# Cross-attention, first batch: keys split by pieces, loads of the second batch moved, transposes between the first projections

**Profiler page.** The page is one execution under the profiler, slowest core; times in us unless marked ns, Lnnn a source line. Parts: engine busy times, 40 slices in busy tenths (PEclk is TensorE's granted clock), DMA queues, the critical chain, the costliest instruction groups (busy, mean ns, idle before and its releaser), DMA issues.

```text
span 1294.3 us, 22787 instructions
## 1 busy us (share of the span) xinstructions
PE 1257.8 (97%) x8604; PEld 599.4 (46%) x8604; DVE 1087.6 (84%) x1972; ACT 980.7 (76%) x1890; POOL 421.1 (33%) x349
## 2 busy tenths in 40 slices
PE   8997999999999999999999999999999999999987
PEld 6643444445544454444544445444544445444323
DVE  6796888998898978898789988889788988899942
ACT  4355778777787778777787777877788778877885
POOL 5662203633063420825017240453307241021301
PEclk8998999999999999999999999999999999999999
DMA  5666373923737255542828337372464516362100
GB/s 157 166 184 135 92 151 96 182 83 89 153 88 158 84 113 140 112 106 84 153 99 157 115 77 162 83 160 87 99 168 83 118 34 133 119 135 34 34 2 17
DMA packets 49333, 143.66 MB, mean 111 GB/s; under 512 B 13604, under 2 KB 16164, under 8 KB 49220
## 3 DMA queue, kind: packets, MB, share of 16 engines
q1 hardware_dynamic: 34248, 101.94, 35.1%
q0 software_dynamic: 14832, 40.27, 12.3%
q10 hardware_dynamic: 144, 0.00, 0.0%
HBM read 87.84 MB, written 53.35 MB: 109 GB/s over the span
## 4 chain that ended last, share of the span: by engine, by line
PE 87%; DVE 5%; ACT 4%; issue 2%; DMA 1%; POOL 1%; SPq 0%; POOLq 0%; DVEq 0%; ACTq 0%
PE psum L1192 29%; PE psum L1158 27%; PE psum L1064 9%; PE psum L1119 6%; PE psum L1096 6%; DVE mx L913 4%; PE psum L1139 2%; PE psum L1071 2%; PE psum L1085 2%; ACT probs L802 2%; ACT probs L811 2%; PE psum L1126 1%; DMA kparts<-whole 1%; DMA qrys<-qparts 1%; PE psum L1109 1%
## 5 line engine op out<-in xcount | busy, mean ns | idle before, releaser
L913 DVE TENSOR_REDUCE mx<-psum 128x1 f32<-128x512 f32 x1536 | 971.2, 684 | 132.3 <-PE psum L1064 131.9
L802 ACT ACTIVATE probs<-psum 128x512 f32<-128x512 f32 (+1 forms) x1592 | 838.1, 599 | 194.1 <-PE psum L1158 194.1
L1158 PE MATMUL psum<-qrys,keys 50*128 50x512 f32 (+1 forms) x1592 | 549.4, 437 | 5.9 <-ACT probs L802 5.0
L1064 PE MATMUL psum<-keys,qrys 48*128 48x512 f32 x1536 | 530.3, 440 | 10.1 <-DMA qrys<-qparts 5.9
L1158 PEld LDWEIGHTS psum<-qrys,keys 50*128 50x128 f32 (+1 forms) x1592 | 253.6, 182 | 413.9 <-ACT probs L802 377.3
L1192 PE MATMUL psum<-probs,vals 128*17 128x512 f32 (+1 forms) x3328 | 439.0, 599 | 3.5 <-ACT probs L811 1.0
L1064 PEld LDWEIGHTS psum<-keys,qrys 48*128 48x128 f32 x1536 | 242.9, 186 | 30.7 <-issue 9.5
L585 POOL TENSOR_TENSOR high<-whole,zero 128x1604 fp32r<-128x1604 f32 (+1 forms) x22 | 56.1, 2552 | 492.0 <-ACT whole L752 460.4
L1192 PEld LDWEIGHTS psum<-probs,vals 128*17 128x17 f32 (+1 forms) x3328 | 55.2, 95 | 135.9 <-issue 107.5
L614 POOL TENSOR_TENSOR rstd<-mv,eps 128x1 f32<-128x1 f32 x32 | 6.6, 205 | 287.7 <-DVE mv L964 215.4
L1096 PE MATMUL psum<-ctxT,wparts 128*128 128x402 f32 (+1 forms) x384 | 88.4, 366 | 4.0 <-DVE negT L946 3.7
(11 more groups left out here) (103 smaller groups left out, 624.6 us busy)
## 6 DMA issues: line engine op xcount, KB each, us to landing
keys<-kparts SPq DMA_DIRECT2D x62, 401.0 KB, 8.9
vunits<-v_stage SPq DMA_DIRECT2D x8, 1768.0 KB, 6.0
vals<-vunits SPq DMA_DIRECT2D x32, 442.0 KB, 4.9
keys<-kparts SPq DMA_DIRECT2D x62, 200.5 KB, 7.1
kparts<-high POOLq DMA_DIRECT2D x15, 802.0 KB, 8.2
kparts<-whole POOLq DMA_DIRECT2D x15, 802.0 KB, 10.1
ctx_in<-in_ctxT SPq DMA_DIRECT2D x7, 1604.0 KB, 6.8
qrys<-qparts SPq DMA_DIRECT2D x62, 128.0 KB, 9.0
```

What stands on the lines that cost most here:

```text
L802: act.activation(probs[0:rows, s % PBUFS, h * BANK:(h + 1) * BANK], s_bank[n % SBANKS][0:rows, :], ACT.Exp, scale=SCALE).then_inc(probs_re ...
L913: dve.tensor_reduce(mx[u % 2][:, i, p, t, c:c + 1], bank, AX.X, ALU.max).then_inc(dve_took, 1)
L1064: mm = pe.matmul(bank, qrys[g][rows, p, t * P:(t + 1) * P], keys[g][rows, p, c * BANK:(c + 1) * BANK], start=True, stop=True)
L1158: pe.matmul(s_bank[n % SBANKS][0:w, :], keys[g][rows, p, kt * P:kt * P + w], qrys[g][rows, p, :], start=True, stop=True).then_inc(scores_r ...
```

**Timings so far.**

| what | before |
|---|---|
| median of 3 runs | 1294.67 us (1294.46 to 1296.0) |
| profiled execution, its own time | 1296.1 us |
| its span in the profile | 1294.3 us |
| PE busy | 1257.8 us (97%) |
| DVE busy | 1087.6 us (84%) |
| ACT busy | 980.7 us (76%) |
| POOL busy | 421.1 us (33%) |
| granted clock of PE, 8 to 16 us / 16 to 20 / 20 to 24 / 24 to 28 | 1.00 / 0.61 / 0.50 / 0.61 |
| granted clock of PE, 28 to 80 us / 80 to 100 / 100 to 120 | 1.00 / 0.97 / 0.77 |

**Reference program.**

```python
q_ = (q @ Wq + bq).reshape(b, lq, 16, 16)
k_ = (k @ Wk + bk).reshape(b, lv, 16, 16)
v_ = (v @ Wv + bv).reshape(b, lv, 16, 16)
scores = jnp.einsum('bqhd,bkhd->bhqk', q_, k_) / 4
attn = jax.nn.softmax(scores, axis=-1)
out = jnp.einsum('bhqk,bkhd->bqhd', attn, v_).reshape(b, lq, 256)
x = q + out @ Wo + bo
return (x - mean(x)) / sqrt(var(x) + 1e-5) * ln_g + ln_b
```

**Patch.** The second half of the first batch's keys is treated as the first half was: ScalarE writes the high part and the whole of each piece, and GpSimd subtracts piece by piece. SyncE issues the loads of the second batch's queries and context ahead of the first store of keys. TensorE makes 12, 4, 4 and 12 transposes behind the last query projection and behind the first three key pieces; these transposes and the 48 of the start write to a bank of the scores in place of a bank of the ring. The argument of `split_projection` for later batches follows the semaphore counts.

```diff
+WARM_BEHIND = {("pq", 0, HALVES - 1): 12, ("fk", 0, 0): 4, ("fk", 0, 1): 4, ("fk", 0, 2): 12}
...
             store_first_q()
+            sp.wait_ge(first_lo, 3)
+            sp.wait_ge(rest_lo, KPIECES - 2)
+            load_x(1)
+            load_ctx(1)
             sp.wait_ge(first_k_low, KPIECES)
             store_first_k()
-            sp.wait_ge(first_lo, 1)
-            load_x(1)
...
             load_v(0, 1)
-            sp.wait_ge(first_lo, 3)
-            sp.wait_ge(rest_lo, KPIECES - 2)
-            load_ctx(1)
             sp.wait_ge(k_written[1], 16 * KQ_STORES)
...
             split_x(1)
-            pool.wait_ge(act_took, took(plan.at["pk", 0, 1, KPIECES - 1]))
-            split_projection(0, KP, k_high[1], k_split[1])
+            for j in range(KPIECES):
+                cols = slice(KFIRST[j], KFIRST[j] + KWIDE[j])
+                pool.wait_ge(act_took, took(plan.at["pk", 0, 1, j]))
+                pool.tensor_tensor(whole[:, cols].bitcast(F32R), whole[:, cols], high_f32[:, cols], ALU.subtract
+                                   ).then_inc(second_k_low, 1)
+            pool.wait_ge(second_k_low, KPIECES)
             store_k(0, 1)
             split_ctx(1)
...
-                    split_projection(b + m, KP, k_high[m], k_split[m])
+                    split_projection(b, KP, k_high[m], k_split[m])
...
                     m = it[2]
+                    if m and j == 0:
+                        act.wait_ge(first_k_written, 16 * KQ_STORES)
                     act.activation(high[:, cols], bank[:, 0:KWIDE[j]], ACT.Identity, bias=bk_col[:, m:m + 1]
                                    ).then_inc(first_k_high, 1)
...
-                if it[0] in ("fk", "gk") or it[:3] == ("pk", 0, 0):
+                if it[0] in ("fk", "gk", "pk"):
                     take_first(n)
...
-            for _ in range(WARM_UP):
-                pe.transpose(ring[RING - 1][:, 0:P], ident[:, :], ident[:, :])
+            def warm(count):
+                for _ in range(count):
+                    pe.transpose(s_bank[0][:, 0:P], ident[:, :], ident[:, :])
+
+            warm(WARM_UP)
             for n in plan.first:
                 item(n)
+                warm(WARM_BEHIND.get(plan.items[n], 0))
```

More of the change, by code:

```diff
@@ L328, in xattn_kernel @@
         first_k_low = sem("first_k_low")
+        second_k_low = sem("second_k_low")
         q_written = [sem(f"q_written{m}") for m in range(HALVES)]
@@ L743, in take @@
                     _, b, m, j = it
-                    if j == 0 and b and m == 0:
+                    if j == 0 and m == 0:
                         for i in range(HALVES):
                             act.wait_ge(q_written[i], 16 * KQ_STORES * b)
-                    elif j == 0 and b:
+                    elif j == 0:
                         act.wait_ge(k_written[0], 16 * KQ_STORES * b)
-                    elif j == 0:
-                        act.wait_ge(first_k_written, 16 * KQ_STORES)
                     act.activation(whole[:, KFIRST[j]:KFIRST[j] + KWIDE[j]], bank[:, 0:KWIDE[j]], ACT.Identity,
```

**Outcome.** The edit hardly moved the run time (-0.49%).

| what | before | after |
|---|---|---|
| median of 20 runs each | 1295.59 us (1293.85 to 1308.52) | 1290.83 us (1286.38 to 1297.17) |
| ratio of the means, 95% interval | | 0.9951 (0.9931 to 0.9971) |
| profiled execution, its own time | 1296.1 us | 1286.38 us |
| its span | 1294.3 us | 1284.6 us |
| PE busy | 1257.8 us (97%) | 1253.4 us (98%) |

The change is a gain of about 0.5%. The profiled execution of after is the fastest of its 20, and it is 9.7 us shorter in span than the one of before, while the medians of the runs differ by 4.8 us and their means by about 6.3 us.

The account below looks back on a forecast made before the run. The bound was taken to be GpSimd's split, the store and the group 2 loads, behind ScalarE's last key piece. Stall 5 + slow clock 1.4 + transposes 0.7 = 7.1 us gain, giving 1287.5 us, range 1284.5 to 1290.5.

Parts of the forecast that it names:

- the earlier key store: Second half of first batch's keys: 6.5 us of GpSimd replaced by about 0.6 and 0.9 us; store about 5 us sooner.
- The wait: TensorE's 5.9 us stall at the maxima of group 2: about 5 us goes, 0.5 to 1 us may stay.
- The slow clock behind the wait: Query projection behind the stall and its neighbours: some 1.4 us lost to the lower clock goes with the stall.
- The transfers: Key store and group 2 loads: with the context load gone from in front, transfers should be no slower than before.
- The transposes: Between the first projections: fill TensorE before the third key piece, delay ScalarE's next split by 1.3 us; net gain 0.7 us.
- All of it kept: Whole kernel: the full 7.1 us comes off the time, as TensorE is the limit afterwards.
- The other side: Before the first scores: moved loads and transposes make group 1's keys late, new 9 us stall, 1297 us; slower 0.04.

**Why the prediction was right in its cause, and where it fell short.**

**The main cause is the earlier key store.** GpSimd used to split the second half of the first batch's keys over the whole width behind the last piece, 2.87 and 3.62 us; now 1.03 us of that are left. The store to DRAM starts 5.4 us sooner (74.97 for 80.39 us), and TensorE no longer waits 5.9 us for the loads of head group 2, which read these keys back. The changed kernel took 0.9951 (0.9931 to 0.9971) of the time before. With the split alone, the loads and transposes left as before, the kernel was at 0.9947 (0.9929 to 0.9964) of the time before; with the loads and transposes but no split it was at 1.0003 (0.9981 to 1.0025), with a wait of 6.6 us.

**The wait.** I forecast that about 5 us of it would go and 0.5 to 1 us stay. All of it went in the traced execution of the changed kernel, and 0.2 us stayed in a second one. The store came 5.4 us sooner, the loads 5.6 us, and the wait fell by 5.7 to 5.9 us: the delay between the producer and the wait came back nearly whole.

**The slow clock behind the wait.** I forecast 1.4 us. The clock was at half (1.2 of 2.4 GHz) from about 99 to 109 us, after TensorE had stood idle from 97.6 us, and the turn behind it came 1.7 us further ahead in the changed kernel than the projection before it. The Trainium skill, "TensorE: Matmul & The Clock Gate", section "Part 1: The HAM clock gate (the "warmup" mystery)", says that throttled is the default state and that activity releases it. The trace of before agrees at this wait: the clock fell while TensorE stood idle and rose again with work; the last part below has a stretch that does not fit so simply. The Trainium skill says in the same section of "TensorE: Matmul & The Clock Gate" that the gate driven by activity passes either half of the pulses or all of them. The traces agree: two-microsecond windows inside a stretch read 0.50 or 1.00, and other values stand where the clock changes.

**The transfers.** I forecast that with the second batch's context load out of the way the store of the keys would be no slower. From the second store issue to the first load issue it took 9.95 us in the changed kernel and 10.14 before. Moving the loads was harmless and worth little: with the split alone, where the context load ran beside the store, it took 10.64 us and 1.1 us of wait stayed in the traced execution, but the ratio was no worse.

**The transposes: this term of the sum failed.** I forecast that transposes put between the first projections, to keep TensorE's clock up, would give a net 0.7 us. The mechanism I named was there. The third key piece came 1.2 us later (18.19 for 17.00 us; I had estimated 1.3), and ran in 1.34 in place of 2.34 us. But the two cancel further than I reckoned: the first query projection of the second batch came 0.4 us earlier than before, and on another chip it came at 90.12 us with the transposes and at 90.07 us without them. There the third piece ran in 1.34 us without them, too, and the clock fell only behind it. What the transposes may still do is to keep a longer slow stretch away: with the split alone one execution ran at half speed to 38 us, while all four traced executions with transposes ran at 1.00 to 40 us. The ratios, 0.9947 without and 0.9951 and 0.9956 with transposes, show no gain from it.

**"All of it kept": this step was too simple.** The forecast took its whole sum of 7.1 us off the time, on the ground that TensorE is the limit once the wait is gone. From 82 to 91 us it is not: the limit there is now VectorE's maxima, 9.06 us without a break. In the pair of traces more than the sum came back, 8.2 us by the first turn of the maxima behind the wait, mainly as the wait gave 0.9 us and the slow clock 0.3 us more than forecast. Over all runs it was less, about 6.3 us by the means (0.9951) and 4.8 us by the medians. From the 1294.67 us that the forecast started with, 0.9951 gives 1288.3 us beside the forecast of 1287.5. That the two lie so close is in part luck: terms that were too small, one that was too large, and slow executions that no term of the sum foresaw offset each other.

Of 30 executions of the changed kernel, the 15 with a mean clock of 0.996 or more took 1286.3 to 1289.7 us, median 1287.9; the 12 at 0.991 or less took 1293.0 to 1297.2; the three between took 1290.1 to 1291.0. The median of its first 20, 1290.83 us, mixes them, and lies just above my range of 1284.5 to 1290.5 us, which was worked out from a time of before 0.9 us lower than the median of its 20 runs. Traces of kernels that differ little from it show half-speed stretches which no wait on a transfer begins: from 17 to 38 us with the split alone, some 5.9 us lost, and 4.0 us more near 1224 to 1232 us; from 62 to 86 us with the keys stored in two parts, 8.1 us; near 1216 to 1232 us with split and loads but no transposes, 4.0 us. That the slower executions of the changed kernel itself lose their time in such stretches is the likely reading of their clocks, but none of them was traced, so it is not shown. What starts a stretch stays open: from 58 to 62 us TensorE was as busy where the clock then fell (1.91 and 1.90 of 2 us) as in the changed kernel's trace, where it did not fall (1.90 and 1.90).

**The other side.** I had given a delayed store of the first half of the keys and a new stall of 9 us as the strongest way to a slower kernel. It did not come: that store was issued at 34.16 us, 0.8 us sooner than before, and no wait for the keys of group 1 appears in the changed kernel's trace.

**What to carry to other kernels.**

Look for work on a whole buffer between the last piece of a producer and a transfer that someone waits for: splitting it by pieces, so that only the last piece is behind the producer, gave the whole gain here, and the wait also carried a slow clock of 1.7 us with it. A filler that keeps the clock up must not stand ahead of a producer that other engines wait for; here it held a piece up by 1.2 us and gave back about as much. When runs of one kernel spread by more than the expected gain, read the granted clock of each execution beside its time before explaining a difference of medians.

**What was not expected of the hardware.**

- Time and mean granted clock of the changed kernel go together over 30 executions: 1286.3 us at 0.999, 1297.2 us at 0.988. The Trainium skill, "TensorE: Matmul & The Clock Gate", section "Part 1: The HAM clock gate (the "warmup" mystery)", says that the number of slow matmuls at the start of a kernel varies from run to run. The clocks of the executions here vary as well, but the slow stretches in the traces lie in the middle and at the end, too.
- The clock can fall while TensorE is busy. With the keys stored in two parts it fell at 62 us, after two windows with 1.91 and 1.90 of 2 us busy, and stayed at half for 24 us, with TensorE busy for 22.7 of them. The longest wait for another engine that TensorE had from 40 to 62 us was 0.5 us.
- A stretch at half speed cost less than half its length: behind the 24 us from 62 to 86 us the kernel was 8.1 us late, and 6.7 us at the last turn of the maxima. VectorE is busy for 8.4 to 9.3 of 10 us in that stage of the changed kernel, so TensorE alone does not set the pace there; that this is the reason is not shown.
